# A gated cross-attention and ternary feed-forward kernel: another order of the work in the first batch, a third x tile quantised in the last one, a loop written out

**Profile.** How to read it: one execution, slowest core, us unless ns; L and a number is a source line. 1 busy time by engine, 2 the same in 40 slices (tenths; PEclk the granted TensorE clock), 3 DMA queues, 4 the chain that set the end, 5 groups by cost and what they waited for, 6 DMA issues and landing times. The chain is left out here.

```text
span 2101.6 us, 39097 instructions
## 1 busy us (share of the span) xinstructions
PE 2025.7 (96%) x13850; PEld 1358.6 (65%) x13850; DVE 1520.0 (72%) x3912; ACT 1026.1 (49%) x2322; POOL 290.2 (14%) x350
## 2 busy tenths in 40 slices
PE   4789999999999999999999999999999998999998
PEld 2456777777777777777777777777777773444443
DVE  5776666676767676777777777777766677999985
ACT  5643334343434343434343444444333336999996
POOL 0000000000000000000000000000000014666664
PEclk9899999999999999999999999999999999999999
DMA  9333443444444434344545454545443363444443
GB/s 294 98 77 63 97 86 96 87 95 86 97 89 93 90 92 91 91 111 111 111 111 111 111 111 111 111 111 111 92 90 83 92 134 85 113 112 115 113 115 88
DMA packets 520868, 219.34 MB, mean 104 GB/s; under 512 B 469888, under 2 KB 473984, under 8 KB 520576
## 3 DMA queue, kind: packets, MB, share of 16 engines
q1 hardware_dynamic: 520704, 217.17, 45.0%
HBM read 82.84 MB, written 23.07 MB: 50 GB/s over the span
## 5 line engine op out<-in xcount | busy, mean ns | idle before, releaser
L636 ACT ACTIVATE QK<-ps 128x512 f16<-128x512 f32 x256 | 152.8, 597 | 954.3 <-PE ps L1082 954.1
L1082 PE MATMUL ps<-xcT,w_k 128*128 128x256 f16 x3072 | 380.3, 274 | 9.4 <-DVE w_q L847 9.4
L1093 PE MATMUL ps<-w_v,xcT 128*128 128x512 f16 x1536 | 374.9, 382 | 12.4 <-DVE VO L815 10.0
L1134 PE MATMUL ps<-w_o,OT 128*128 128x512 f16 x1536 | 376.1, 381 | 8.5 <-DVE w_o L847 8.5
L1082 PE MATMUL ps<-xcT,w_q 128*128 128x256 f16 x3072 | 378.5, 273 | 2.0 <-DVE w_q L847 2.0
L1082 PEld LDWEIGHTS ps<-xcT,w_q 128*128 128x128 f16 x3072 | 301.2, 98 | 91.5 <-DVE w_q L847 2.8
L1082 PEld LDWEIGHTS ps<-xcT,w_k 128*128 128x128 f16 x3072 | 301.9, 98 | 45.7 <-issue 9.5
L914 DVE SCALAR_TENSOR_TENSOR QK<-ps,QK 128x512 f16<-128x512 f32 x256 | 176.7, 690 | 189.5 <-ACT QK L636 189.1
L644 ACT ACTIVATE Pf<-ps,nb_,bscl 128x256 f32<-128x256 f32 x512 | 283.0, 560 | 35.2 <-DVE nb_ L894 34.8
L1134 PEld LDWEIGHTS ps<-w_o,OT 128*128 128x128 f16 x1536 | 150.9, 98 | 188.9 <-issue 12.0
L919 DVE SCALAR_TENSOR_TENSOR OT<-ps,OT 128x256 f16<-128x256 f32 x256 | 108.7, 424 | 190.4 <-ACT OT L651 190.4
(11 more groups left out here) (145 smaller groups left out, 1859.1 us busy)
## 6 DMA issues: line engine op xcount, KB each, us to landing
area<-in_x_dram SPq DMA_DIRECT2D x32, 512.0 KB, 4.1
area<-in_ctx_dram SPq DMA_DIRECT2D x16, 512.0 KB, 3.8
PT<-Ps SPq DMA_TRANSPOSE x512, 2.5
x<-area SPq DMA_DIRECT2D x16, 512.0 KB, 3.0
VO<-in_L_ffn_w_gate_dram SPq DMA_DIRECT2D x32, 256.0 KB, 3.0
VO<-in_L_ffn_w_up_dram SPq DMA_DIRECT2D x32, 256.0 KB, 3.0
VO<-in_L_ffn_w_down_dram SPq DMA_DIRECT2D x32, 256.0 KB, 3.0
out_dram<-area SPq DMA_DIRECT2D x32, 256.0 KB, 2.4
```

The lines of the kernel that those rows point to most:

```text
L1082: done = nc.tensor.matmul(QKp[i % 2][:, side * S:(side + 1) * S], w[:, i // Q, pw, kt, i % Q * P:(i % Q + 1) * P], xcT[:, par, side, pm, k ...
L1093: done = nc.tensor.matmul(bank[:, :], xcT[:, par, 1, pm, kt, t * P:(t + 1) * P], w_view["v"][:, group, pw, kt, :], start=(kt == 0 and (pm, ...
L1134: done = nc.tensor.matmul(Yp[t][:, :], OT[:, i % 2, po, t * P:(t + 1) * P], w_view["o"][:, i // Q, pw, i % Q, :], start=(i == 0 and (po, p ...
```

**Old kernel.**

- time, median of 3 runs (range): 2101.49 us (2101.16 to 2103.53)
- the profiled execution, own time / span: 2103.53 / 2101.6 us
- PE busy: 2025.7 us (96% of the span)
- DVE, ACT, POOL busy: 1520.0, 1026.1, 290.2 us
- PE busy in 40 slices of 52.5 us: 4789999999999999999999999999999998999998
- granted TensorE clock in the same slices: 9899999999999999999999999999999999999999

**Task.**

```python
# x, ctx: (16, 256, 512) f32; Wq, Wk, Wv: (512, 2048); Wo: (2048, 512)
# w_gate, w_up: (2048, 512); w_down: (512, 2048)
def attn(inputs_q, inputs_kv):                 # 16 heads of 128
    q = (inputs_q @ Wq).reshape(b, 256, 16, 128) / sqrt(128)
    k = (inputs_kv @ Wk).reshape(...); v = (inputs_kv @ Wv).reshape(...)
    p = softmax(einsum('bqhd,bkhd->bhqk', q, k))
    return einsum('bhqk,bkhd->bqhd', p, v).reshape(b, 256, 2048) @ Wo

def ffn(x):                                    # bit_linear: x quantised to 8 bits
    h = silu(bit_linear(x, w_gate)) * bit_linear(x, w_up)   # a row, w to -1/0/1
    return bit_linear(rms_norm(h, ln_weight), w_down)

x = x + tanh(g_xattn[0]) * attn(layernorm(x), ctx)
x = x + tanh(g_ffn[0]) * ffn(layernorm(x))
```

**Modification.** The loads of the two gates are issued after all the first weights, x and context; V's third chunk is loaded ahead of the transposes of x. On ACT x is split between the squares of k and those of q, and the tanh of the gate moves to step 4. PE projects k of head 0 once Wk's chunk is split, and waits for Wq's only before q. Wo's bound moves from step 5 to step 4 and its first chunk is split at the end of step 4, ahead of V's second chunk. The next batch's x statistics, normalisation, split and transposes, and the context's split, move one or two steps later in the first batch. In the last batch the x of a third feed-forward tile is prepared by DVE and POOL, and the feed-forward's step 0 leaves it out. The feed-forward's loop over tiles is written out in place of a hardware loop.

```diff
-        SPLITS = (("k", 0), ("q", 0), ("v", 0), ("k", 1), ("q", 1), ("v", 1), ("o", 0), ("v", 2),
-                  ("k", 2), ("q", 2), ("o", 1), ("v", 3), ("k", 3), ("q", 3), ("o", 2), ("o", 3))
+        SPLITS = (("k", 0), ("q", 0), ("v", 0), ("k", 1), ("q", 1), ("o", 0), ("v", 1), ("v", 2),
+                  ("q", 2), ("k", 2), ("o", 1), ("v", 3), ("k", 3), ("q", 3), ("o", 2), ("o", 3))
...
# SP, step(): turn(b + 1, 1) at first-batch step 9 -> 10; turn(b + 1, 0) at 13 -> 14
...
             load_c(0)
             load_x(0)
-            (the two gate loads)
             load_weight("k", 0)
             load_weight("q", 0)
             load_weight("v", 0)
             turn(0, 1)
             load_weight("v", 1)
+            load_weight("v", 2)
             turn(0, 0)
-            load_weight("v", 2)
             load_weight("v", 3)
             load_weight("k", 1)
             load_weight("q", 1)
             load_c(1)
             load_x(1)
+            (the two gate loads)
...
# POOL, after the last batch
             sh.round_x(nc, pool, 0)
             sh.round_x(nc, pool, 1)
+            sh.quant_x(nc, pool, 2)
+            pool.wait_ge(sh.xT_in[0], 16)
+            sh.round_x(nc, pool, 2)
...
# ACT
             split_c(0)
             squares("k", 0)
+            split_x(0)
             squares("q", 0)
-            split_x(0)
-            (wait for the gate, tanh)
...
-                if i == 5:
-                    split_high("o", 0)
             def first_step_end(i):
-                if i == 6:
-                    split_high("k", 2)
-                    split_high("q", 2)
...
                 if i == 2:
                     split_high("q", 1)
+                    squares("o", 1)
                 if i == 3:
-                    squares("o", 1)
                     squares("o", 2)
+                if i == 4:
+                    (wait for the gate, tanh)
+                    split_high("o", 0)
                     split_high("v", 1)
-                if i == 4:
                     squares("k", 2)
                 if i == 5:
                     squares("q", 2)
                     split_high("v", 2)
+                if i == 6:
+                    split_high("q", 2)
+                    split_high("k", 2)
...
                 if i == 8:
+                    split_high("v", 3)
                     squares("k", 3)
-                    split_high("v", 3)
...
# ACT, step(): split_c(b + 1) at first-batch step 8 -> 9; split_x(b + 1) at 11 -> 12
...
# DVE
-                if i == 5:
-                    scale(5)
...
             def first_step_low(i):
                 if i == 1:
                     split_low("v", 0)
+                if i == 7:
+                    split_low("k", 2)
+
+            def first_step_middle(i):        # new: just after qk_low
                 if i == 2:
                     split_low("k", 1)
-                if i == 5:
-                    split_low("o", 0)
+                if i == 3:
+                    last_max("o")
+                if i == 4:
+                    scale(5)
             def first_step_end(i):
...
-                if i == 3:
-                    last_max("o")
                 if i == 4:
+                    split_low("o", 0)
                     split_low("v", 1)
...
                 if i == 6:
-                    split_low("k", 2)
+                    split_low("q", 2)
                 if i == 7:
-                    split_low("q", 2)
                     split_low("o", 1)
...
# DVE, step(), first batch: split_c_low 8 -> 9, x_stats 8 -> 10, norm_x 10 -> 12
...
# DVE, next_part(), last batch
+                if i == 11:
+                    dve.wait_ge(sh.xs_done["int"], 1)
+                    dve.wait_ge(sh.xs_done["dq"], 2)
+                    sh.x_stats(nc, dve, 2, xraw[:, 0, :], sh.x1_second, 16)
+                if i == 12:
+                    sh.x_scale(nc, dve, 2)
...
# PE, first_step()
-                pe.wait_ge(wlo_done, split_at("q", i // Q))
+                pe.wait_ge(wlo_done, split_at("k", 0) if i == 0 else max(split_at("k", i // Q), split_at("q", i // Q)))
                 if i == 0:
                     wait(pe, cT_in, TURN)
                     project(0, 0, 1, 0)
+                    pe.wait_ge(wlo_done, split_at("q", 0))
+                    wait(pe, xT_in, TURN)
                     project(0, 0, 0, 0).then_inc(qk_done, 1)
...
-                    if i == 5:
-                        whole_bound("o")       # was ahead of scores(0, i - 1)
...
                     project(0, i, 1, 0).then_inc(qk_done, 1)
+                if i == 4:
+                    whole_bound("o")
...
# feed_forward, run()
-            with e.Fori(4, TILES - 2, 2) as t:
+            for t in range(4, TILES - 2, 2):
                 step(t, 0)
                 step(t + 1, 1)
...
# POOL, DVE: no x of tile t + 2 in step 0 (if x2 and t > 0)
# ACT: x_int(t + 1) from step 2 on instead of step 1
```

More of the change, by code:

```diff
@@ L459, in step @@
             def step(b, i):
-                if i == (9 if first(b) else 4) and not last(b):
+                if i == (10 if first(b) else 4) and not last(b):
                     turn(b + 1, 1)
@@ L482, in step @@
                     store_x1(b - 1)
-                if i == 13 and not last(b):
+                if i == (14 if first(b) else 13) and not last(b):
                     turn(b + 1, 0)
@@ L512, in _ @@
             load_x(0)
-            sp.dma_start(sh.gsb[:, 0:1], next_gate.rearrange("(a n) -> a n", a=1).to_broadcast([P, 1])).then_inc(sh.gate_in, 16)
-            sp.dma_start(gsb[:, 0:1], gate.rearrange("(a n) -> a n", a=1).to_broadcast([P, 1])).then_inc(gate_in, 16)
             load_weight("k", 0)
@@ L526, in _ @@
             load_x(1)
+            sp.dma_start(sh.gsb[:, 0:1], next_gate.rearrange("(a n) -> a n", a=1).to_broadcast([P, 1])).then_inc(sh.gate_in, 16)
+            sp.dma_start(gsb[:, 0:1], gate.rearrange("(a n) -> a n", a=1).to_broadcast([P, 1])).then_inc(gate_in, 16)
             for b in range(NB):
@@ L619, in _ @@
             squares("k", 0)
+            split_x(0)
             squares("q", 0)
-            split_x(0)
-            act.wait_ge(gate_in, 16)
-            nc.scalar.activation(gsb[:, 1:2], gsb[:, 0:1], ACT.Tanh).then_inc(gate_tanh, 1)
             split_high("k", 0)
@@ L689, in first_step_end @@
                     split_high("q", 1)
+                    squares("o", 1)
                 if i == 3:
-                    squares("o", 1)
                     squares("o", 2)
+                if i == 4:
+                    act.wait_ge(gate_in, 16)
+                    nc.scalar.activation(gsb[:, 1:2], gsb[:, 0:1], ACT.Tanh).then_inc(gate_tanh, 1)
+                    split_high("o", 0)
                     split_high("v", 1)
-                if i == 4:
                     squares("k", 2)
@@ L727, in step @@
                 if not last(b):
-                    if i == (8 if first(b) else 3):
+                    if i == (9 if first(b) else 3):
                         split_c(b + 1)
-                    if i == 11:
+                    if i == (12 if first(b) else 11):
                         split_x(b + 1)
@@ L994, in step @@
                 qk_low(b, i)
+                if first(b):
+                    first_step_middle(i)
                 if live(b, i, 3):
@@ L1007, in step @@
                         ctxt_scale(b + 1)
-                    if i == (8 if first(b) else 3):
+                    if i == (9 if first(b) else 3):
                         split_c_low(b + 1)
-                    if i == 8:
+                    if i == (10 if first(b) else 8):
                         x_stats(b + 1)
-                    if i == 10:
+                    if i == (12 if first(b) else 10):
                         norm_x(b + 1)
@@ L1205, in step @@
             def step(b, i, par):
-                if i == 0:
+                if i == 0 and not first(b):
                     wait(pe, xT_in, TURN * (b + 1))
@@ L1380, in step @@
                     weighted(t, i, 0)
-                if x2:
+                if x2 and t > 0:
                     quant_x(t + 2, i)
@@ L1437, in step @@
                     silu(t, i, 2)
-                if x1_ and not (isinstance(t, int) and t < 1):
+                if x1_ and not (isinstance(t, int) and t < 2):
                     x_int(t + 1, 1 - i)
@@ L1548, in step @@
                 x2, x1_, now, last, last2 = has
+                x2 = x2 and t > 0
                 if now:
```

**After the run.** New time over old: 0.991, so faster.

| | before | changed |
|---|---|---|
| time, median (range) | 2101.67 us (2101.16 to 2103.53) | 2082.36 us (2082.05 to 2083.58) |
| ratio to before, 95% interval | | 0.991 (0.9897 to 0.9922) |
| the profiled execution, own time / span | 2103.53 / 2101.6 us | 2082.56 / 2080.8 us |
| start of PE's first scores | 35.64 us | 30.73 us |
| start of step 5's V tile on PE | 82.96 us | 70.20 us |

What follows compares the result with a forecast made beforehand. The prediction took PE (96% busy) to bound the kernel nearly everywhere, leaving only its idle time and the slow clock after it to win. Its terms summed to -11 us, less 0.5 for new waits: 2091 us, range 2083 to 2100.

Steps and rivals of the forecast that it cites:

- the term of 2.5 us for the wait in the second half of the first batch: Step 10's V tile wait: later statistics and normalisation of the next x free DVE and ACT, -2.5 us of 6.3.
- Wo's term: Step 5, PE's 8.52 us wait for Wo's low part: -4 us of wait and -1 us of clock.
- The start, forecast 3 us: Kernel start: k projected early 2.5 us, gates loaded last about 1, x's split ahead giving 0.4 back; together -3 us.
- Projecting k before Wq is ready: Start: PE waits 9.44 us for Wq's low part though k needs only Wk; projecting k early takes 2.5 us off.
- booked at their 1 us of issue: Start: loading the gates last was to bring the weights about 1 us sooner.
- about half of 8.52 back: Step 5, PE's wait for Wo's low part: DVE 8 tenths busy, none of its work gone, so -4 us.
- the 0.5 us kept for new waits: Whole kernel: 0.5 us taken off the forecast gain of 11 us for small new waits.
- The feed-forward, forecast 1 us: Feed-forward: PE's wait of 1.22 us for tile 2's x goes, -1 us.
- The written-out loop, forecast nothing: Feed-forward loop over tiles: brings nothing, since PE already runs through the loop without an idle gap.
- The way to the other side: Step 4's stacked ACT and DVE work delays step 5's QK evictions, spreading over steps 5 to 8: about 2107 us; slower: 0.07.

**Why the prediction was right in direction and too small.**

The forecast was 2091 us (2083 to 2100), faster; measured were 2082.36 us, 19.3 us down instead of 11. The direction was right, and the three places were where the time lay; the sum (3 + 5 + 2.5 + 1, less 0.5) was not. The step that failed most is the term of 2.5 us for the wait in the second half of the first batch: there the order of the later weight splits, which was put at nothing, and the preparation of the next batch gave 7.8 us together. Next comes Wo's term, 7.3 us instead of 5. The start and the feed-forward were each half a microsecond off, the start with the wrong cause.

The main cause, outright: the first batch's work stood in an order in which DVE and ACT did things nobody waited for ahead of things that PE waited for. With only Wo's first bound and split put back into their old place the kernel lost 7.3 us of its 19.3; with only the next batch's preparation back in its earlier steps, 4.3; with only the old order of the later weight splits, 3.5; with only the old start, 3.4. They add up to 18.5 of 19.3. By time alone only the first stands clear of the changed kernel's interval (each time is known to about 3.4 us); the other three are seen in the traces. At the V tile of step 13, near the end of the first batch, the same four are 7.7, 3.9, 3.2 and 3.9, 18.7 of 20.0 us. Some 1.9, 0.4 and 0.7 us of the first three stood there already ahead of the steps that were put back, which leaves 16 to 17 of 20. So most of what each part gives does not depend on the others, and 3 to 4 us of the gain may belong to none of them alone.

- **The start, forecast 3 us.** The size was about right (3.4 by time, 3.9 at step 13), the terms were not. Projecting k before Wq is ready, booked at 2.5 us, is worth nothing that shows: with PE made to wait for Wq again the kernel took 2081.39 us. The first scores hang on V's fourth chunk, the last of V's loads, issued behind the transposes of x; DVE idles 4.70 us for it. What moved it was the DMA queue: two gate loads of 0.5 KB ahead of the weights, booked at their 1 us of issue, left the queues all but empty for about 2 us; put back alone they cost 2.8 us at the first scores, 1.75 us at step 13 and 2.1 us in time. The rest came with x's split, V's third load and the tanh together; which of them is open. The step that failed here took a wait of PE for the path, without asking what PE would wait for next.
- **Wo's wait in step 5, forecast 5 us with its clock.** It was 7.3 us by time, and about 6.6 from step 4's scores to step 5's V tile. The step that failed is "about half of 8.52 back", on the ground that DVE was 8 tenths busy and nothing of its work goes away. The wait fell to 3.29 us, by 5.2 instead of 4, and a wait of 1.60 us for DVE's QK just ahead of it went too. DVE did not bound that stretch: PE, ACT and DVE waited for one another in turn. Before, DVE read Wo's bound at 73.44 us, more than 6 us after PE had it (66.10 + 0.81), because V's second chunk was split first; ACT then idled 3.65 us for the scale (PE, DVE and ACT of the kernel before):

```profile
66.10 0.81 PE L1158 MATMUL ps<-opart,ones 128*128 128x1 f32 x6
...
71.18 2.35 DVE L847 SCALAR_TENSOR_TENSOR w_v<-w_o,wscl,w_v 128x2048 f16<-128x2048 f32 x1
73.44 0.15 DVE L828 TENSOR_SCALAR wclip<-ps 128x1 f32<-128x1 f32 x1
...
74.63 2.00 ACT L616 ACTIVATE w_o<-w_v,wscl 128x2048 f16<-128x2048 f32 x1 [3.65 <-DVE wscl L841]
```

  In the changed kernel DVE reads it 1.5 us after PE has it (61.26 against 58.93 + 0.81). From 60 to 90 us DVE was busy 20.47 us before and 26.19 us after, ACT 19.11 and 22.39, PE 18.77 and 25.00: all three had room at once.
- **The V tile's wait, forecast 2.5 us (and put in step 10; it was step 9).** Steps 6 to 13 gave 7.3 us (20.04 - 12.76). With only the next batch's preparation put back the kernel lost 3.9 us at step 13 and 4.3 by time, where 2.5 of 6.3 had been booked. The order of the later splits, 3.2 to 3.5 us, was not in the sum at all, though the trace of before shows PE waiting 2.02 us for q's chunk in step 8 and the twelve matmuls of k after it at 2.54 instead of 1.47 us, and DVE waiting 2.85 us for ACT's half of V's fourth chunk ahead of the preparation (PE, then DVE, of the kernel before):

```profile
106.13 1.50 PE L1082 MATMUL ps<-xcT,w_q 128*128 128x256 f16 x12 [2.02 <-DVE w_q L847]
...
108.70 2.54 PE L1082 MATMUL ps<-xcT,w_k 128*128 128x256 f16 x12
```

```profile
118.27 2.35 DVE L847 SCALAR_TENSOR_TENSOR w_v<-w_o,wscl,w_v 128x2048 f16<-128x2048 f32 x1 [2.85 <-ACT w_v L616]
120.54 1.41 DVE L809 SCALAR_TENSOR_TENSOR csplit<-area,cmax,csplit 128x512 f16<-128x512 f32 x2
...
123.59 0.68 DVE L815 SCALAR_TENSOR_TENSOR VO<-ps,VO 128x512 f16<-128x512 f32 x1
```

  Of this place 1.85 and 1.21 us came back as waits of steps 10 and 11 while 1.28 us of step 12 went: 1.8 us net, more than the 0.5 us kept for new waits.
- **The feed-forward, forecast 1 us.** From its first matmul to the second chunk of tile 2 it took 17.95 us before and 16.47 after: 1.5 us, by the traces alone. The third tile's preparation in the last batch delays nothing: the gain is 20.0 us at step 13 and still 19.3 at the first matmul of the feed-forward, and the difference lies in the last heads of attention, whose matmuls ran at other clocks and whose waits for DMA were others. Neither feed-forward change was put back alone.
- **The written-out loop, forecast nothing.** The traces agree: a tile takes 10.36 us in both (1848.26 to 1858.62 us after, 1869.06 to 1879.42 before, from one output product to the next).
- **The way to the other side**, that the work stacked into step 4 stalls step 5: the stack is there, but PE waits 3.29 us for Wo's chunk in step 5, where it was 8.52. Ahead of the stack PE waits 1.97 us for Wq's second chunk in step 4, where it did not wait before; that takes back part of the early gain (7.1 us at step 3's scores, 5.0 at step 4's).

**What to carry to other kernels.**

Where several in-order engines wait for one another, the busy share of one of them is no bound on what a better order returns: find the result that is ready and unread longest, and see what stands ahead of its reader. Follow an early gain one wait further, to what the engine will need next, before booking it. And keep tiny loads out of the head of a queue that large first loads stand in.

**What the runs showed of the hardware beyond that.**

- Two loads of 0.5 KB took 5.8 and 6.3 us to land and left the queues at 0 to 6 GB/s for five slices of 0.35 us, where nearly 400 GB/s flow on without them.
- DVE instructions of 128x2 elements, 0.17 us alone, took 0.90 and 1.07 us beside two POOL operations on two tensors each; the second ended together with POOL's second.
- The granted clock moves the time of the same instructions by up to 1.7 us at the end of attention: the last twelve matmuls of 512 columns took 4.44 us before, 3.79 us in the changed kernel and 2.75 us with the start put back. The granted clock of these stretches was 0.62, 0.73 and 1.00, so TensorE stood mostly at 1.2 GHz, about half the time, and not at all, and else at 2.4 GHz; in all three it had idled 1.9 to 2.9 us ahead of each of the last two heads. That is how the kernel with the old start, 3.9 us later at step 13, is only 2.1 us later at the first matmul of the feed-forward (1736.79 against 1734.68 us). Why the clock falls in one of them and not in another is left open. Differences of 2 us between such kernels are better read from the start of one and the same instruction in the two traces than from the total, and those of 1 us from neither.
